# Two weightings and a last scaling of the second norms on GpSimd instead of VectorE

## The chip, the cores and the metric

The kernel runs on the eight cores of one Trainium2 chip. Each core computes two of the sixteen images and nothing is exchanged between cores. The time is the device time of the slowest core, in microseconds.

## The reference

The input x has 16 images of 56 by 56 tokens with 32 channels. What is computed, in order:

```
x = x + window_attention(group_norm(x))          # 7x7 windows, shifted by 3, 4 heads
t = x as 3136 tokens an image
u = (t - mean(t)) / sqrt(var(t) + 1e-5)           # over the 32 channels of a token
t = t + token_attention(u)
t = t + experts((t - mean(t)) / sqrt(var(t) + 1e-5))

token_attention(u):
    sim = softmax(cosine similarities / 0.5, rows) + softmax(the same, columns)
    y = u - 0.1 * sim @ u
    return (y - mean(y)) / sqrt(var(y) + 1e-6) * ln_w + ln_b
```

This case is about what stands between the mix `sim @ u` and the experts. Both norms there run over 32 channels: the one inside token_attention, with its weights ln_w and ln_b, and the one ahead of the experts. Here they are together called the second norms.

## The kernel before

Tokens lie on the partitions: 25 tiles of 128 tokens with 32 channels for each image, so that one image is an array of 128x800 in float32 (`un[:, i]`, `yt[:, i]`, `t_tm[:, i]`, `sq[:, i]`), and a value for each token is 128x25 (`ssq`, `half`, `inv`, `dev`, `total`, `mean`). `t2` and `u2` hold both images with the image inside the tile, so writing one image into them skips 32 channels at a time.

The kernel has three blocks, one after the other: `window_attention`, `token_attention`, `gates_experts`. In a block each engine has a program of its own, written out by hand, and engines wait for each other by semaphores. At the end of a block all engines meet. Nothing plans the order: it is the order of the calls in each engine's program.

The end of `token_attention` is what the change touches. VectorE's program ends (L1537 to L1551) with, for each image i:

- `add_mix(i)` (L1448): adds the mix to `un`; step 1 of the counter `n_dve[i]`. For image 1 the mix is first transposed out of PSUM (`turn_mix(1)`, L1443 and L1444). Every token of `un` has mean zero already, and so has the mix of such tokens, so this norm needs no centring.
- `spread_mixed(i)` (L1454 to L1458): sum of the squares over channels, then a multiplication and addition on 25 columns (`half`), then a reciprocal. The squares and the root are ScalarE's (`squares`, `root`).
- `weighted(i)` (L1462): `yt = un * ln_w`, the 32 weights repeated over the tiles.
- `scaled(i)` (L1468, L1471): `yt` times the root, then `t2 = t + yt`.
- `second_centre(i)` (L1475 to L1479): sum over channels, mean, subtraction into `yt`.
- `second_spread(i)` (L1483 to L1487) as the first one, again with ScalarE's squares and root.
- `second_scaled(i)` (L1491): `u2 = yt` times the root.

The images take turns, so that one image's pass stands where the other waits for ScalarE. `n_dve[i]` counts image i's passes on VectorE, `n_act[i]` ScalarE's four steps for it. GpSimd's last work in the block is at L1572, where it adds `ln_b` to `t_tm`.

TensorE has nothing to compute during the norms. It runs filler products (`idle_products`, L109: a 128x128 matrix by 512 columns, the result unused), some after each listed step of `n_dve` (L1288 to L1291).

In `gates_experts` TensorE first transposes chunks of `u2` (L1824), VectorE copies them out of PSUM (L1682), TensorE multiplies them by the gates' weights (L1813).

Of the kernel before, what the change touches and what calls it, by code (L numbers as in the profile page):

```python
# [8 lines left out]
ALU = mybir.AluOpType  # L9
AX = mybir.AxisListType  # L10
# [6 lines left out]
BATCH, HW, C = 16, 56, 32  # L17
IMAGES = BATCH // CORES
# [894 lines left out]
def token_attention(nc, d, res):  # L913

    with ExitStack() as ctx:  # L915
        sb = lambda name, shape, dt=F32: ctx.enter_context(nc.sbuf_tensor(name, shape, dt))
        sem = lambda name: ctx.enter_context(nc.semaphore(name))
# [59 lines left out]
        hi1_in, parts_in, turn_mm, turn_act, turn_dve = sem("b_hi1_in"), sem("b_parts_in"), sem("b_turn_mm"), sem("b_turn_act"), sem("b_turn_dve")  # L977
        right_in, sd_done, back_done, un_done = sem("b_right_in"), sem("b_sd_done"), sem("b_back_done"), sem("b_un_done")

        n_half = sem("b_n_half")  # L980
        n_dve, n_act = [sem(f"b_n_dve{i}") for i in range(IMAGES)], [sem(f"b_n_act{i}") for i in range(IMAGES)]
        block = ctx.enter_context(nc.Block())

# [84 lines left out]
        def by_channel(m, tiles=range(TILES)):  # L1068
            return m[:, None, :].broadcast_to([128, len(tiles), C])
# [35 lines left out]
        def _(pe):  # L1105
# [179 lines left out]

            pe.wait_ge(y_turned, 3)
            idle_products(pe, psum[:, 0], ident16, 4)
            for i, step, count in ((1, 1, 3), (0, 2, 3), (0, 4, 2), (0, 5, 3), (1, 2, 3), (1, 4, 1), (0, 6, 3), (0, 7, 3), (1, 5, 3), (0, 8, 3),  # L1288
                                   (0, 9, 3), (1, 6, 3), (1, 7, 3), (0, 10, 3), (0, 12, 2), (1, 8, 3), (1, 9, 3), (0, 13, 3), (1, 10, 3), (1, 12, 2)):
                pe.wait_ge(n_dve[i], step)  # L1290
                idle_products(pe, psum[:, 0], ident16, count)  # L1291

        @block.scalar
        def _(act):
            def sums_group(i, s):
                t, k, c0, w = S_GROUPS[s]
                m = rows_of(t)
                if s in KEPT:
                    free_slot(act, i, s)
                    out = slot(i, s)[0:m, 0:w]  # L1300
                elif s in FIRST_ODD:
                    out = e_sums[i][0:m, c0:c0 + w]
                else:
                    out = e_last[0:m, 0:w]
                src = bank_of(JOB["s", i, s])[0:m].rearrange("p a n -> p (a n)")[:, 0:w]
                act.activation(out, src, ACT.Exp, scale=2 / XSCALE ** 2,  # L1306
                               accum_out=sums[0:m, i, t, k:k + 1]).then_inc(job_out, 1)

            def probabilities(n, c):
                m = rows_of(n % TILES)  # L1310
                if c == 0 and n >= P_BUFS:
                    act.wait_ge(f_mm, n - P_BUFS + 1)
                    act.wait_ge(w_done, n - P_BUFS + 1)
                if c == 0 and n == P_BUFS - 1:
                    act.wait_ge(halves_mm, 2 * IMAGES)
                act.activation(prob[n % P_BUFS][0:m, c * GR:(c + 1) * GR].rearrange("p (a n) -> p a n", a=2),  # L1316
                               bank_of(JOB["p", n, c])[0:m, :, 0:CH], ACT.Exp, scale=2 / XSCALE ** 2).then_inc(job_out, 1)

            def rows_out(i):
                act.wait_ge(halves_mm, 2 * (i + 1))  # L1320
                act.wait_ge(own_mm, i + 1)
                if i:
                    act.wait_ge(col_st, 128 * i)
                    act.wait_ge(rs_done, i)
                act.copy(row_sb[:], row_banks[:, :, 0:CH + 64]).then_inc(rows_ev, 1)

            def log_sums(i):
                act.wait_ge(rs_done, i + 1)
                if i:
                    act.wait_ge(rp, i)  # L1330
                act.activation(r_log[:], r_sum[:], ACT.Ln, scale=1 / PSCALE).then_inc(ln_done, 1)

            def weights_out(g):

                tiles = GROUPS[g]
                k = g - g // len(WEIGHT_GROUPS) + 1
                act.wait_ge(z_done, k)
                if g >= Z_SETS:
                    act.wait_ge(y_mm, GROUPS[g - Z_SETS][-1] + 1)
                act.copy(z16[:, g % Z_SETS, 0:len(tiles), :], z_set[:, (k - 1) % Z_SETS, 0:len(tiles), :]).then_inc(z_act, 1)  # L1340

            def mix_out():
                act.wait_ge(z_mm, 1)
                at = 0
                for k in range(2):
                    w = C * len(Y_SPLIT[k])
                    act.activation(y_out[:, at:at + w], y_banks[:, k, 0:w], ACT.Copy, scale=-MIX / (PSCALE * YSCALE)).then_inc(y_ev, 1)  # L1347
                    at += w

            def squares(i, k):  # L1350

                act.wait_ge(n_dve[i], (1, 9)[k])
                act.activation(sq[:, i], (un, yt)[k][:, i], ACT.Square).then_inc(n_act[i], 1)

            def root(i, k):
                act.wait_ge(n_dve[i], (4, 12)[k])
                act.activation(dev[:, i], inv[:, i], ACT.Sqrt).then_inc(n_act[i], 1)

            act.wait_ge(turn_mm, BY_ACT + 1)
            act.copy(*turned_chunk(BY_ACT)).then_inc(turn_act, 1)  # L1360
            act.wait_ge(const, 3)
            for j, (kind, a, b) in enumerate(JOBS):
                act.wait_ge(job_mm, j + 1)
                if kind == "s":
                    sums_group(a, b)
                    if (a, b) == (1, 3):
                        rows_out(0)
                    if (a, b) == (1, last_group(12)):
                        log_sums(0)
                else:  # L1370
                    probabilities(a, b)
                    if (a, b) == (0, NGR - 1):
                        rows_out(1)
                    if (a, b) == (8, NGR - 1):
                        log_sums(1)

                    for g, tiles in enumerate(GROUPS):
                        if len(tiles) > 1 and (a, b) == (min(tiles[-1] + 3, IMAGES * TILES - 1), 1 if tiles[-1] + 3 < IMAGES * TILES else NGR - 1):
                            weights_out(g)
                    if (a, b) == (TILES + 2, NGR - 1):  # L1380
                        mix_out()
            act.preload_act_table_set(SQRT_SET)
            squares(0, 0)
            squares(1, 0)
            root(0, 0)
            root(1, 0)
            squares(0, 1)
            root(0, 1)
            squares(1, 1)
            root(1, 1)  # L1390

        @block.vector
        def _(dve):
# [63 lines left out]
                dve.wait_ge(n_dve[i], 3)  # L1457
                dve.reciprocal(inv[:, i], half[:, i]).then_inc(n_dve[i], 1)  # L1458

            def weighted(i):  # L1460
                dve.wait_ge(n_dve[i], 1)
                dve.tensor_tensor(yt[:, i], un[:, i], by_channel(ln_w), ALU.mult).then_inc(n_dve[i], 1)  # L1462

            def scaled(i):
                c = yt[:, i]
                dve.wait_ge(n_dve[i], 5)
                dve.wait_ge(n_act[i], 2)
                dve.tensor_tensor(c, c, spread(dev, i), ALU.mult).then_inc(n_dve[i], 1)  # L1468
                dve.wait_ge(n_dve[i], 6)
                dve.wait_ge(t_ready, 1)  # L1470
                dve.tensor_tensor(t2[:, :, i, :], t_tm[:, i], c, ALU.add).then_inc(n_dve[i], 1)  # L1471

            def second_centre(i):
                dve.wait_ge(n_dve[i], 7)
                dve.tensor_reduce(total[:, i], t2[:, :, i, :], AX.X, ALU.add).then_inc(n_dve[i], 1)  # L1475
                dve.wait_ge(n_dve[i], 8)
                dve.tensor_scalar(mean[:, i], total[:, i], 1 / C, None, ALU.mult).then_inc(n_half, 1)
                dve.wait_ge(n_half, i + 1)
                dve.tensor_tensor(yt[:, i], t2[:, :, i, :], spread(mean, i), ALU.subtract).then_inc(n_dve[i], 1)  # L1479

            def second_spread(i):
                dve.wait_ge(n_act[i], 3)
                dve.tensor_reduce(ssq[:, i], sq[:, i], AX.X, ALU.add).then_inc(n_dve[i], 1)  # L1483
                dve.wait_ge(n_dve[i], 10)
                dve.tensor_scalar(half[:, i], ssq[:, i], 1 / C, 1e-5, ALU.mult, ALU.add).then_inc(n_dve[i], 1)
                dve.wait_ge(n_dve[i], 11)
                dve.reciprocal(inv[:, i], half[:, i]).then_inc(n_dve[i], 1)  # L1487

            def second_scaled(i):
# [48 lines left out]
            turn_mix(1)  # L1538
            add_mix(1)
            spread_mixed(0)  # L1540
            weighted(0)
            spread_mixed(1)
            scaled(0)
            weighted(1)
            second_centre(0)
            scaled(1)
            second_spread(0)
            second_centre(1)
            second_scaled(0)
            second_spread(1)  # L1550
            second_scaled(1)  # L1551

# [1 line left out]
        def _(pool):  # L1554
# [15 lines left out]
            for m in prob:  # L1570
                pool.memset(m[:, N:], 0.0).then_inc(pads, 1)
            pool.tensor_tensor(t_tm[:].rearrange("p b t c -> p (b t) c"), t_tm[:].rearrange("p b t c -> p (b t) c"),  # L1572
                               ln_b[:, None, :].broadcast_to([128, IMAGES * TILES, C]), ALU.add).then_inc(t_ready, 1)


CHUNKS = [(4 * k, min(4 * k + 4, TILES)) for k in range(-(-TILES // 4))]
# [404 lines left out]
```

## Time and profile before

| | |
|---|---|
| median of 3 runs | 455.12 us (454.93 to 455.51) |
| the profiled execution | 454.63 us, span 452.8 us (cores 450.3 to 452.8) |
| TensorE busy | 402.0 us (89%) |
| VectorE busy | 345.7 us (76%) |
| ScalarE busy | 329.0 us (73%) |
| GpSimd busy | 58.7 us (13%) |
| second norms | about 401 to 424 us |

The span goes from the first to the last instruction of the slowest core; the device time of that execution is 1.8 us longer. Shares of busy time are averages over stages with different limits. In the rows a line number L... is that of kernel.py, PE is TensorE, PEld its loading of weights, DVE VectorE, ACT ScalarE, POOL GpSimd. The program's names in the rows are those of tiles: `parts` stands for `sq` and `yt`, `b_tok` for the values of 128x25, `t` and `u` for `t_tm` or `t2` and `un` or `u2`.

### The profile page before, as it was taken

To read this page: it belongs to the slowest core of one execution; us is meant where nothing else is said; L and a number is where in the kernel's file an instruction comes from. 1 tells how busy PE (TensorE), PEld (TensorE's weight loads), DVE (VectorE), ACT (ScalarE), POOL (GpSimd) and SP (SyncE) were. 2 spreads that over 40 slices of the span, in tenths; PEclk is the share of its full clock that TensorE was granted. 3 is DMA by queue.
4 is the path that set the end of the run, shared out by engine and by line. 5 is a ranking of instruction groups with operands and counts; after the bars stand their busy time and mean duration, and the time that the engine had idled before them with its cause. 6 is when DMAs were issued, how large, how long until landed. Compare 5 with 4: busy or idle time off the path is not lost. (4 is left out here: it accounts for less than half of the span.)

```text
span 452.8 us, 8647 instructions; the slowest of 8 cores (450.3 to 452.8 us)
## 1 busy us (share of the span) xinstructions
PE 402.0 (89%) x3512; PEld 176.9 (39%) x3512; DVE 345.7 (76%) x427; ACT 329.0 (73%) x562; POOL 58.7 (13%) x64
## 2 busy tenths in 40 slices
PE   0599999988789898889999999998999999978895
PEld 0367877865442122212323332322233333322353
DVE  2566687796567540555799999999999999999771
ACT  2319778686569999999999888886998988531441
POOL 0674643220163000000000000000000000000000
PEclk9999999999889999999999999999999999999998
DMA  7000000000010000000000000000000000000001
GB/s 186 0 0 3 1 3 0 3 1 0 4 39 16 0 1 3 2 0 3 2 2 1 4 1 0 1 1 1 2 0 1 1 2 1 1 0 0 2 2 74
DMA packets 2064, 4.17 MB, mean 9 GB/s; under 512 B 600, under 2 KB 1160, under 8 KB 2024
## 3 DMA queue, kind: packets, MB, share of 16 engines
q1 hardware_dynamic: 1480, 2.95, 2.3%
q10 hardware_dynamic: 544, 0.66, 0.5%
q8 instruction: 28, 0.46, 0.4%
q14 instruction: 12, 0.10, 0.1%
HBM read 2.13 MB, written 0.84 MB: 7 GB/s over the span
## 5 line engine op out<-in xcount | busy, mean ns | idle before, releaser
L1401 DVE SCALAR_TENSOR_TENSOR b_wid<-b_prob 128x3136 f16<-128x3136 f32 (+1 forms) x50 | 168.2, 3417 | 3.6 <-ACT b_prob L1316 3.6
L1316 ACT ACTIVATE b_prob<-b_psum 128x784 f32<-128x784 f32 (+1 forms) x200 | 152.6, 827 | 23.2 <-PE b_psum L1111 11.7
L1190 PE MATMUL b_psum<-b_prob,b_u_sc 128*32 128x384 f32 (+3 forms) x800 | 86.2, 506 | 1.8 <-ACT b_y_out L1347 1.1
L1111 PE MATMUL b_psum<-right,left 99*128 99x392 f16 (+1 forms) x400 | 85.3, 332 | 1.6 <-ACT b_prob L1316 1.3
L1306 ACT ACTIVATE b_wid<-b_psum 128x1088 f32<-128x1088 f32 (+12 forms) x72 | 73.2, 1026 | 10.4 <-PE b_psum L1120 9.8
L1111 PEld LDWEIGHTS b_psum<-right,left 99*128 99x128 f16 (+1 forms) x400 | 30.4, 98 | 81.3 <-ACT b_prob L1316 65.8
L1120 PE MATMUL b_psum<-right,left 96*128 96x512 f16 (+8 forms) x188 | 47.0, 356 | 11.5 <-ACT b_wid L1306 7.8
L1031 DVE TENSOR_TENSOR b_prob<-b_wid,b_prob 128x1344 f32<-128x1344 f32 (+12 forms) x16 | 17.6, 1119 | 25.7 <-ACT b_wid L1306 25.6
L1670 POOL MEMSET c_gate<- 96x64 f32 x1 | 0.1, 148 | 283.5 <-POOLq L915 283.5
L1120 PEld LDWEIGHTS b_psum<-right,left 96*128 96x128 f16 (+1 forms) x188 | 13.3, 99 | 51.2 <-ACT b_wid L1306 35.6
L1157 PE MATMUL b_psum<-b_wid,b_ones 128*32 128x392 f32 (+16 forms) x256 | 33.2, 429 | 0.1
L1031 DVE TENSOR_TENSOR b_e_sum<-b_wid,b_e_sum 128x1344 f32<-128x1344 f32 (+12 forms) x16 | 20.7, 1314 | 14.5 <-ACT b_wid L1306 14.3
L335 PE MATMUL a_ps_s<-a_k_heads,a_q_pair 64*98 64x196 f32 x128 | 27.7, 362 | 3.4 <-DVE a_k_heads L648 2.7
L664 DVE TENSOR_TENSOR a_prob<-a_ps_s,a_bias 98x784 f32<-98x784 f32 x16 | 15.4, 962 | 19.2 <-PE a_ps_s L335 19.0
L1190 PEld LDWEIGHTS b_psum<-b_prob,b_u_sc 128*32 128x32 f32 (+1 forms) x800 | 19.2, 108 | 26.9 <-issue 23.1
L285 POOL TENSOR_TENSOR a_prob<-a_prob,a_peak 98x784 f32<-98x784 f32 x15 | 22.5, 1502 | 35.3 <-DVE a_peak L668 35.2
L1208 PE MATMUL b_psum<-b_wid,b_z 128*32 128x416 f16 (+5 forms) x400 | 24.9, 334 | 1.4 <-ACT b_z L1340 1.2
L335 PEld LDWEIGHTS a_ps_s<-a_k_heads,a_q_pair 64*98 64x98 f32 x128 | 21.3, 176 | 8.2 <-issue 4.6
L109 PE MATMUL b_psum<-ident 128*128 128x512 f16 x75 | 19.5, 382 | 3.9 <-DVE b_y_tm L1444 1.2
L374 PE MATMUL a_ps_o<-a_prob_t,a_v_mask 98*64 98x49 f32 x512 | 18.2, 224 | 1.9 <-ACT a_prob_t L530 1.9
L552 ACT ACTIVATE a_prob<-a_prob 98x784 f32<-98x784 f32 x16 | 13.8, 860 | 8.1 <-POOL a_prob L285 8.0
L530 ACT COPY a_prob_t<-a_ps_t 98x784 f32<-98x784 f32 x16 | 13.0, 812 | 8.0 <-PE a_ps_t L355 7.7
(287 smaller groups left out, 457.7 us busy)
## 6 DMA issues: line engine op xcount, KB each, us to landing
a_x_cm<-x SPq DMA_DIRECT2D x1, 784.0 KB, 7.0
right<-left SPq DMA_DIRECT2D x3, 196.0 KB, 3.2
w_sb<-w SPq DMA_DIRECT2D x2, 256.0 KB, 7.5
out<-d_o_all SPq DMA_DIRECT2D x1, 512.0 KB, 2.9
pack<-c_pack ACTq DMA_DIRECT2D x1, 374.0 KB, 9.1
out<-d_o_all SPq DMA_DIRECT2D x1, 288.0 KB, 3.1
b_col_dram<-b_row_sb SPq DMA_DIRECT2D x14, 1.5 KB
pack<-c_pack ACTq DMA_DIRECT2D x1, 131.0 KB, 7.3
```

Of the source, the lines that this page charges most:

```text
L109: pe.matmul(bank, ident16[:], ident16[:, None, :].broadcast_to([128, 4, 128]), start=True, stop=True)
L285: pool.tensor_tensor(s, s, peak[:, u % 2, :, None].broadcast_to([P2, NWIN * 2, L]), ALU.subtract).then_inc(sub_done, 1)
L335: end = pe.matmul(ps_s[0:P2, i // 2, i % 2 * 2 * P2:(i % 2 + 1) * 2 * P2], q_pair[n % 2][s, w].rearrange("p i l -> p (i l)"), k_heads[n % ...
L1031: eng.tensor_tensor(total, new, total, ALU.add).then_inc(added, 1)
L1111: end = pe.matmul(out[:, a, :], left[i][0:rows, t * 128:t * 128 + m], right[i][0:rows, n0 + a * h:n0 + (a + 1) * h], start=True, stop=True)
L1120: end = pe.matmul(bank[0:m, a, 0:h], left[i][0:K_S, t * 128:t * 128 + m], right[i][0:K_S, c0 + a * BANK:c0 + a * BANK + h], start=True, st ...
L1157: end = pe.matmul(row_banks[q * C:(q + 1) * C, k, a:b], ones[:], slot(i, s)[:, CH * x + a - c0:CH * x + b - c0], start=t == 0 and a == 0, ...
L1190: end = pe.matmul(y_banks[q * C:(q + 1) * C, k, 0:w], u_sc[0:m, i, t, :], group_columns(prob[n % P_BUFS][0:m], q, k), start=t == 0, stop=F ...
L1208: end = pe.matmul(y_banks[q * C:(q + 1) * C, k, 0:C * len(tiles)], z16[0:m, g % Z_SETS, n - GROUPS[g][0], :], group_columns(wid[n % W_BUFS ...
L1306: act.activation(out, src, ACT.Exp, scale=2 / XSCALE ** 2, accum_out=sums[0:m, i, t, k:k + 1]).then_inc(job_out, 1)
L1316: act.activation(prob[n % P_BUFS][0:m, c * GR:(c + 1) * GR].rearrange("p (a n) -> p a n", a=2), bank_of(JOB["p", n, c])[0:m, :, 0:CH], ACT ...
L1401: dve.scalar_tensor_tensor(wid[n % W_BUFS][0:m, 0:N], p, PSCALE * C1 / C2, p, ALU.add, ALU.mult, accum_out=w_sum[0:m, n:n + 1]).then_inc(w ...
```

## The change

The two calls of `weighted` and the call of `second_scaled(0)` are taken out of VectorE's program and GpSimd gets the three passes. It does the weighting of image i once `n_dve[i]` has reached 1, and the last scaling of image 0 once ScalarE's fourth step of image 0 is done and image 1's subtraction (`n_dve[1]` at 8) too. `scaled(i)` now waits for the new counter `weighted`. As the weighting no longer counts in `n_dve`, all later steps have numbers lower by one, in ScalarE's waits and in the list of TensorE's filler products, which has also become shorter and has another order.

```diff
-            for i, step, count in ((1, 1, 3), (0, 2, 3), (0, 4, 2), (0, 5, 3), (1, 2, 3), (1, 4, 1), (0, 6, 3), (0, 7, 3), (1, 5, 3), (0, 8, 3),
-                                   (0, 9, 3), (1, 6, 3), (1, 7, 3), (0, 10, 3), (0, 12, 2), (1, 8, 3), (1, 9, 3), (0, 13, 3), (1, 10, 3), (1, 12, 2)):
+            for i, step, count in ((1, 1, 3), (0, 2, 3), (0, 4, 2), (1, 2, 3), (1, 4, 1), (0, 5, 3), (0, 6, 3), (0, 7, 3), (0, 8, 3), (1, 5, 3),
+                                   (1, 6, 3), (0, 9, 3), (0, 11, 2), (1, 7, 3), (1, 8, 3), (1, 9, 3), (1, 11, 2)):
                 pe.wait_ge(n_dve[i], step)
                 idle_products(pe, psum[:, 0], ident16, count)
...
-            def weighted(i):
-                dve.wait_ge(n_dve[i], 1)
-                dve.tensor_tensor(yt[:, i], un[:, i], by_channel(ln_w), ALU.mult).then_inc(n_dve[i], 1)
-
             def scaled(i):
                 c = yt[:, i]
-                dve.wait_ge(n_dve[i], 5)
+                dve.wait_ge(weighted, i + 1)
                 dve.wait_ge(n_act[i], 2)
                 dve.tensor_tensor(c, c, spread(dev, i), ALU.mult).then_inc(n_dve[i], 1)
...
             spread_mixed(0)
-            weighted(0)
             spread_mixed(1)
             scaled(0)
-            weighted(1)
             second_centre(0)
             scaled(1)
             second_spread(0)
             second_centre(1)
-            second_scaled(0)
             second_spread(1)
             second_scaled(1)
...
+            for i in range(IMAGES):
+                pool.wait_ge(n_dve[i], 1)
+                pool.tensor_tensor(yt[:, i], un[:, i], by_channel(ln_w), ALU.mult).then_inc(weighted, 1)
+            pool.wait_ge(n_act[0], 4)
+            pool.wait_ge(n_dve[1], 8)
+            pool.tensor_tensor(u2[:, :, 0, :], yt[:, 0], spread(dev, 0), ALU.mult).then_inc(u2_done, 1)
```

## Rows read from the trace of the kernel before

**Rows 1.** The cores: span and mean granted TensorE clock of core 2.
```profile
core 2: 452.8 us, clock 0.988
```

**Rows 2.** VectorE in order of time, 401 to 424 us: start, duration, line, operation, tiles, [idle before].
```profile
401.69 0.98 DVE L1448 SCALAR_TENSOR_TENSOR u<-b_y_tm,u 128x800 f32<-128x800 f32 x1
403.45 0.62 DVE L1443 STREAM_TRANSPOSE b_y_tm<-b_psum 128x416 f32<-128x416 f32 x1 [0.77 <-PE b_psum L1219]
...
404.56 0.99 DVE L1448 SCALAR_TENSOR_TENSOR u<-b_y_tm,u 128x800 f32<-128x800 f32 x1
405.47 0.98 DVE L1454 TENSOR_REDUCE b_tok<-parts 128x25 f32<-128x800 f32 x1
406.49 0.18 DVE L1456 TENSOR_SCALAR b_tok<-b_tok 128x25 f32<-128x25 f32 x1
...
406.93 0.93 DVE L1462 TENSOR_TENSOR parts<-u,late_sb 128x800 f32<-128x800 f32 x1
407.78 0.97 DVE L1454 TENSOR_REDUCE b_tok<-parts 128x25 f32<-128x800 f32 x1
...
410.19 0.99 DVE L1471 TENSOR_TENSOR t<-t,parts 128x800 f32<-128x800 f32 x1
411.10 0.98 DVE L1462 TENSOR_TENSOR parts<-u,late_sb 128x800 f32<-128x800 f32 x1
412.00 0.98 DVE L1475 TENSOR_REDUCE b_tok<-t 128x25 f32<-128x800 f32 x1
...
418.71 0.99 DVE L1479 TENSOR_TENSOR parts<-t,b_tok 128x800 f32<-128x800 f32 x1
419.62 0.98 DVE L1491 TENSOR_TENSOR u<-parts,b_tok 128x800 f32<-128x800 f32 x1
420.64 0.99 DVE L1483 TENSOR_REDUCE b_tok<-parts 128x25 f32<-128x800 f32 x1
421.66 0.18 DVE L1485 TENSOR_SCALAR b_tok<-b_tok 128x25 f32<-128x25 f32 x1
...
422.48 0.99 DVE L1491 TENSOR_TENSOR u<-parts,b_tok 128x800 f32<-128x800 f32 x1 [0.29 <-ACT b_tok L1357]
```

**Rows 3.** ScalarE in order of time, the squares of image 1.
```profile
419.73 0.87 ACT L1353 ACTIVATE parts<-parts 128x800 f32<-128x800 f32 x1 [1.86 <-DVE parts L1479]
```

**Rows 4.** GpSimd, then VectorE ahead of it, in order of time, 128 to 142 us.
```profile
128.76 1.53 POOL L1567 TENSOR_TENSOR u<-u,b_back 128x800 f32<-128x800 f32 x1 [10.39 <-DVE b_back L1509]
130.39 2.21 POOL L1569 TENSOR_SCALAR b_u_sc<-u 128x800 f32<-128x800 f32 x1
132.57 1.54 POOL L1567 TENSOR_TENSOR u<-u,b_back 128x800 f32<-128x800 f32 x1
...
136.63 3.60 POOL L1572 TENSOR_TENSOR t<-t,late_sb 128x1600 f32<-128x1600 f32 x1
...
128.46 0.15 DVE L1509 TENSOR_TENSOR b_back<-b_inv_sd,longest 128x2 f32<-128x2 f32 x1
```

**Rows 5.** VectorE in order of time: two passes beside GpSimd's.
```profile
132.58 1.55 DVE L1515 COPY gate_w<-late_sb 32x16 f32<-32x16 f32 x1
...
136.98 4.60 DVE L1031 TENSOR_TENSOR b_e_sum<-b_wid,b_e_sum 128x1280 f32<-128x1280 f32 x1 [2.65 <-ACT b_wid L1306]
```

**Rows 6.** Groups by line and shape, VectorE, 136.5 to 141.55 us: busy, mean ns | idle.
```profile
L1031 DVE TENSOR_TENSOR b_e_sum<-b_wid,b_e_sum 128x1344 f32<-128x1344 f32 x1 | 1.5, 1543 | 0.0
```

**Rows 7.** Stretches: length, busy PE, PEld, DVE, ACT, POOL, granted clock, DMA share, GB/s.
```profile
118.00:122.00 4.00, 2.29 (x23) 1.47 (x21) 1.76 (x4) 2.18 (x3) 0.38 (x2) 0.94 0.03 8
122.00:124.00 2.00, 2.00 (x13) 1.36 (x12) 0.69 (x1) 1.12 (x2) 0.00 (x0) 0.50 0.00 0
420.00:424.00 4.00, 2.87 (x13) 0.88 (x12) 3.07 (x5) 1.08 (x3) 0.20 (x3) 1.00 0.00 0
424.00:430.00 6.00, 5.51 (x75) 3.23 (x74) 4.63 (x8) 3.66 (x7) 0.13 (x1) 1.00 0.00 1
```

**Rows 8.** TensorE in order of time, the filler products of the norms begin.
```profile
404.59 3.18 PE L109 MATMUL b_psum<-ident 128*128 128x512 f16 x12 [1.21 <-DVE b_y_tm L1444]
```

More of the change, by code:

```diff
@@ L978, in token_attention @@
         right_in, sd_done, back_done, un_done = sem("b_right_in"), sem("b_sd_done"), sem("b_back_done"), sem("b_un_done")
-        n_half = sem("b_n_half")
+        n_half, weighted, u2_done = sem("b_n_half"), sem("b_weighted"), sem("b_u2_done")
         n_dve, n_act = [sem(f"b_n_dve{i}") for i in range(IMAGES)], [sem(f"b_n_act{i}") for i in range(IMAGES)]
@@ L1350, in squares @@
             def squares(i, k):
-                act.wait_ge(n_dve[i], (1, 9)[k])
+                act.wait_ge(n_dve[i], (1, 8)[k])
                 act.activation(sq[:, i], (un, yt)[k][:, i], ACT.Square).then_inc(n_act[i], 1)
             def root(i, k):
-                act.wait_ge(n_dve[i], (4, 12)[k])
+                act.wait_ge(n_dve[i], (4, 11)[k])
                 act.activation(dev[:, i], inv[:, i], ACT.Sqrt).then_inc(n_act[i], 1)
@@ L1458, in spread_mixed @@
                 dve.reciprocal(inv[:, i], half[:, i]).then_inc(n_dve[i], 1)
-            def weighted(i):
-                dve.wait_ge(n_dve[i], 1)
-                dve.tensor_tensor(yt[:, i], un[:, i], by_channel(ln_w), ALU.mult).then_inc(n_dve[i], 1)
             def scaled(i):
                 c = yt[:, i]
-                dve.wait_ge(n_dve[i], 5)
+                dve.wait_ge(weighted, i + 1)
                 dve.wait_ge(n_act[i], 2)
                 dve.tensor_tensor(c, c, spread(dev, i), ALU.mult).then_inc(n_dve[i], 1)
-                dve.wait_ge(n_dve[i], 6)
+                dve.wait_ge(n_dve[i], 5)
                 dve.wait_ge(t_ready, 1)
@@ L1473, in second_centre @@
             def second_centre(i):
+                dve.wait_ge(n_dve[i], 6)
+                dve.tensor_reduce(total[:, i], t2[:, :, i, :], AX.X, ALU.add).then_inc(n_dve[i], 1)
                 dve.wait_ge(n_dve[i], 7)
-                dve.tensor_reduce(total[:, i], t2[:, :, i, :], AX.X, ALU.add).then_inc(n_dve[i], 1)
-                dve.wait_ge(n_dve[i], 8)
                 dve.tensor_scalar(mean[:, i], total[:, i], 1 / C, None, ALU.mult).then_inc(n_half, 1)
@@ L1483, in second_spread @@
                 dve.tensor_reduce(ssq[:, i], sq[:, i], AX.X, ALU.add).then_inc(n_dve[i], 1)
+                dve.wait_ge(n_dve[i], 9)
+                dve.tensor_scalar(half[:, i], ssq[:, i], 1 / C, 1e-5, ALU.mult, ALU.add).then_inc(n_dve[i], 1)
                 dve.wait_ge(n_dve[i], 10)
-                dve.tensor_scalar(half[:, i], ssq[:, i], 1 / C, 1e-5, ALU.mult, ALU.add).then_inc(n_dve[i], 1)
-                dve.wait_ge(n_dve[i], 11)
                 dve.reciprocal(inv[:, i], half[:, i]).then_inc(n_dve[i], 1)
```

## The prediction

> **What bounds the kernel now.** I read the cores first [rows 1]: core 2 is the slowest of the eight with 452.8 us, so it sets the time and I work on it. The chain of waits names only the last stage, so for the norms I took the order of time of VectorE between 401 and 424 us [rows 2]. There it runs nearly without a break: each pass of 128x800 elements takes 0.93 to 0.99 us and the next starts as it ends. The only idle times are 0.77 us ahead of the transposition at 403.45 and 0.29 us before the last scaling, which starts at 422.48. VectorE therefore sets the end of this stage, and the experts begin only when it is done: taking a pass off VectorE can move the end, unless something else is then late. GpSimd is idle there; its prices stand elsewhere in the trace [rows 4].
>
> **What is removed from VectorE.** Three passes, each read from the start of the pass that follows it, because the ends overlap the next start by some hundredths.
> - Weighting of image 0 (406.93): the sum of image 1 starts at 407.78, and would start where the weighting did, 0.85 us earlier.
> - Weighting of image 1 (411.10): the sum over image 0 starts at 412.00. But this pass also hid that the sum needs the addition issued just before it, which starts at 410.19 and ends at 411.18. Without it the sum can start at 411.21 (0.03 us for the wait between two passes), so 0.79 us are gained, not 0.90.
> - Last scaling of image 0 (419.62 to 420.60): the next pass, the sum of the squares of image 1, needs ScalarE's squares. Those start at 419.73 and end at 420.60 [rows 3], behind the subtraction that starts at 418.71. The sum starts at 420.64. It would do so with VectorE empty too: this removal is worth 0.04 us at the most, 0.02 in the sum. The square is what is late next.
>
> So 0.85 + 0.79 + 0.02 = 1.66 us, if GpSimd disturbs nobody.
>
> **What GpSimd's passes cost.** A pass of this kind and size, two inputs of 128x800 in float32 with the small factor spread inside each tile, took 1.53 us. The addition of ln_b, which repeats 32 channels over the tiles as the weighting does, took 3.60 us for 1600 columns, half of it 1.80. A scaling of 128x800 by a constant took 2.21 us [rows 4]. The weighting is nearest to the second: I take 1.80 us, bounds 1.53 and 2.21. The last scaling has the form of the first: 1.53, upper bound 2.21. GpSimd started 0.15 us after the VectorE pass it waited for (128.46 + 0.15 = 128.61, start 128.76) [rows 4]; I take 0.1 us, since start and end of such short passes blur.
>
> By the GPSIMD Engine Reference of the Trainium skill (section 3.1, Elementwise), a two-input pass of 2048 columns takes 4497 ns; in proportion 800 columns would be an estimated 1.76 us, and the sum below would be 0.89 in place of 0.85.
>
> **Who is held up by them.** The two engines stand in each other's way in this trace [rows 5]. A VectorE addition of 1280 columns out of SBUF, started beside GpSimd's 3.60 us pass, took 4.60 us, though one of 1344 columns alone took 1.54 [rows 6]: it ended at 141.58, 1.35 us after GpSimd's end (136.63 + 3.60 = 140.23), so it did its whole work after that. A copy of 16 columns, one input from SBUF, took 1.55 us beside GpSimd's pass of 132.57 to 134.11 [rows 4] and ended with it. So not only passes with two inputs wait: a small one with a single input did.
>
> The placing of the two weightings now decides.
> - Image 0: GpSimd starts at 401.69 + 0.98 + 0.1 = 402.77 and ends at 404.57. VectorE is idle to 403.45 and then transposes out of PSUM to 404.53. The addition of image 1, two inputs from SBUF, starts at 404.56: 0.01 us too early. A held pass of 800 columns ends some 0.85 us after the release (1.35 us for 1280, in proportion), here 405.42, not later than now, so nothing is lost. At 2.21 us the release is at 404.98 and the addition ends at 404.98 + 0.85 = 405.83, which is 0.28 late.
> - Image 1: GpSimd starts at 404.56 + 0.99 + 0.1 = 405.65 and ends at 407.45. VectorE sums image 0 meanwhile (405.47 to 406.45). That sum is covered, but behind it stands the small multiplication and addition on 25 columns at 406.49, SBUF to SBUF, one input, as the held copy. If it is held like the copy, it ends at 407.45 + 0.03 = 407.48 and not at 406.67: 0.81 us lost, and the reciprocal, the sum of image 1 and all that follows start that much later. Bounds: nothing, if so small a pass isn't held; 0.55 at 1.53 us; at 2.21 us for both weightings, the end is at 405.83 + 0.1 + 2.21 + 0.03 = 408.17, together 1.50 lost.
> - The last scaling: the subtraction of image 1 ends at 418.71 + 0.99 - 0.85 = 418.85, GpSimd runs from 418.95 to 420.48. VectorE's sum of squares starts at 419.79 and its small pass at 421.66 - 0.85 = 420.81, 0.33 us after GpSimd is done. At 2.21 us GpSimd would end at 421.16 and hold that pass by 0.35.
>
> For the small pass of 25 columns no row here shows an overlap. By the Trainium skill (SBUF — State Buffer, Who interferes with whom), copy and tensor_scalar can run in a mode that takes both of VectorE's ports, the second shared with GpSimd; and VectorE: DVE Perf Modes (Mode 2×_2P) lets an odd count in when source and destination match. By that rule the pass is held and the time is the forecast's; it is the rule that speaks against this change, as sums alone would be undisturbed.
>
> **The new waits.** GpSimd's queue holds nothing behind the three passes but the end of the block. VectorE's scaling of image 0 waits for the first weighting (404.57) and stands behind both spreads, so later than 407.8; that of image 1 waits for the second (407.45) and comes after 412: both are early. Nobody waits for the last scaling but the block's end, two microseconds later. No DMA is moved and SyncE's queue is untouched. TensorE's filler products fall from 59 to 50 (counted in the list of their waits, the first four included), and the ones behind image 0's last scaling go: after the three behind the subtraction (from 418.9; 12 took 3.18 us [rows 8], so three take 0.8) the next ones wait for the sum of squares, which ends at 419.79 + 0.99 = 420.78. That is a pause of about 1.1 us where now 1.21 us stand before 404.59 [rows 8], with another at the block's end soon after it, where the last products end about 1 us before the experts' first transpositions.
>
> **Sum.** 1.66 - 0.81 = 0.85 us gained. The profiled execution took 454.63 us (span 452.8, 1.8 around it), so it becomes 453.8. The median of the runs before, 455.12, is 0.49 above that execution; I carry this over: 455.12 - 0.85 = 454.27, **454.3 us**. That is 0.19% less, and about 0.2% (0.91 us) is what a measurement of this kernel can tell from no change. With both weightings at 1.53 us the gain is 1.66 - 0.55 = 1.11 (454.0), at 2.21 it is 0.16 less the last overlap's 0.35, a loss of 0.19 (455.3).
>
> **Rivals.**
> - *The small pass isn't held.* Then 1.66 us are gained: 453.5 us. For it: it may slip in before GpSimd's reads are under way or between them, as it lasts only 0.18 us. Against it: the copy in [rows 5], of 16 columns only, was held to the end. Chance 0.15.
> - *GpSimd is slower than the near rows*, towards 2.21 us for each pass, with overlaps at the addition of image 1 and at the last small pass: 455.0 to 455.3, about 455.1. Only a row of another operation speaks for it. Chance 0.1.
> - *TensorE's clock falls* (this one ends slower). The fewer products leave the two pauses above close together. From 118 to 122 us TensorE was busy 2.29 of 4 us and the granted clock stood at 0.50 from 122 to 124, while from 420 to 424, busy 2.87 of 4, it stayed at 1.00 [rows 7]. The last three products go from there, 0.8 us, and 2.1 of 4 is no more than it was in the earlier stretch. The experts' first stage then starts at 1.2 GHz in place of 2.4. There TensorE is busy 5.51 of 6 us (424 to 430) [rows 7], so each microsecond at half clock does about half the work: a fall that lasts 3 us of it costs 1.5 us. The end: 455.12 - 0.85 + 1.5 = 455.8 us, slower by 0.65. It decides if a late core falls for over 1.7 us of that stage; below that the gain survives. Against it: the whole stage is at 1.00 now, with a pause of the same length at 404. Chance 0.2.
>
> **How the numbers follow.** Forecast 0.55, the rivals 0.15, 0.1 and 0.2. The forecast's own spread (454.0 to 454.5 from the price of the weighting, and three tenths for the runs) lies on both sides of the limit of 0.91 us: I count 0.21 of its 0.55 as faster, 0.34 as same. Faster: 0.21 + 0.14 from the first rival = 0.35. Slower by over 0.91 us: a third of the clock rival and a little of the second, 0.09. Same: the remaining 0.56. The range leaves out one in ten on each side: 453.4 (a little under the case without a hold) to 455.7 (most of the clock rival).
>
> **What would show it.** Small pass of 25 columns in the first spread of image 0: near 1.0 us in place of 0.18, ending with GpSimd's second weighting (else near 0.18). GpSimd's passes 1.8, 1.8 and 1.5 us. The sum of squares of image 1 starting 2.02 us after the last subtraction's start, with about 1 us of idle VectorE ahead of it released by ScalarE. Granted clock 1.00 from 401 to 430 us; any 0.50 there is the third rival. From the start of the first addition of the mix (401.69) to the end of the last scaling (422.48 + 0.99 = 423.47): 21.78 us now, 20.93 by the forecast, 20.12 without a hold. The prediction is wrong if that stretch moves by another amount, or if it moves so and the end doesn't follow.

## The result and the profile after

| | before | after |
|---|---|---|
| median, both kernels timed in turn (20 executions each) | 455.22 us | 454.03 us |
| ratio, with its 95% interval | | 0.9975 [0.9968, 0.9982] |
| profiled execution | 454.63 us, span 452.8 us | 454.28 us, span 452.5 us |
| first addition of the mix to the end of the last scaling | 21.78 us | 20.98 to 21.00 us |

0.9975 of 455.22 us is 1.14 us less; the interval says 0.82 to 1.46 us less. A second measurement of the same pair, further down, gave 0.9973 [0.9964, 0.9981]. The forecast was 0.85 us less. Both kernels have executions that are some 40 us slower (one of 20 each here): a median counts them, a ratio and its interval leave them out.

VectorE of the changed kernel in order of time, as in [rows 2] (start, duration, line, operation, tiles, [idle before]). This is core 3, whose stage begins 0.95 us earlier than that of core 2 there:

```profile
400.74 0.98 DVE L1448 SCALAR_TENSOR_TENSOR u<-b_y_tm,u 128x800 f32<-128x800 f32 x1
402.50 0.62 DVE L1443 STREAM_TRANSPOSE b_y_tm<-b_psum 128x416 f32<-128x416 f32 x1 [0.77 <-PE b_psum L1219]
...
403.61 0.99 DVE L1448 SCALAR_TENSOR_TENSOR u<-b_y_tm,u 128x800 f32<-128x800 f32 x1
404.52 0.98 DVE L1454 TENSOR_REDUCE b_tok<-parts 128x25 f32<-128x800 f32 x1
405.54 1.07 DVE L1456 TENSOR_SCALAR b_tok<-b_tok 128x25 f32<-128x25 f32 x1
406.64 0.32 DVE L1458 RECIPROCAL b_tok<-b_tok 128x25 f32<-128x25 f32 x1
406.87 0.93 DVE L1454 TENSOR_REDUCE b_tok<-parts 128x25 f32<-128x800 f32 x1
407.83 0.18 DVE L1456 TENSOR_SCALAR b_tok<-b_tok 128x25 f32<-128x25 f32 x1
...
416.98 0.99 DVE L1475 TENSOR_TENSOR parts<-t,b_tok 128x800 f32<-128x800 f32 x1
418.91 0.99 DVE L1479 TENSOR_REDUCE b_tok<-parts 128x25 f32<-128x800 f32 x1 [0.94 <-ACT parts L1353]
...
420.75 0.99 DVE L1487 TENSOR_TENSOR u<-parts,b_tok 128x800 f32<-128x800 f32 x1 [0.29 <-ACT b_tok L1357]
```

And GpSimd in the same view, which had nothing there before:

```profile
401.81 1.88 POOL L1570 TENSOR_TENSOR parts<-u,late_sb 128x800 f32<-128x800 f32 x1 [260.83 <-DVE u L1448]
404.69 1.89 POOL L1570 TENSOR_TENSOR parts<-u,late_sb 128x800 f32<-128x800 f32 x1 [1.00 <-DVE u L1448]
418.12 1.53 POOL L1573 TENSOR_TENSOR u<-parts,b_tok 128x800 f32<-128x800 f32 x1 [11.55 <-DVE parts L1475]
```

Three things are to be seen. The multiplication and addition on 25 columns (L1456) takes 1.07 us at 405.54 and 0.18 us at 407.83: the first (L1456, 1.06 to 1.07 us on all eight cores) stands beside GpSimd's second weighting and ends 0.03 us after it (405.54 + 1.07 = 406.61; 404.69 + 1.89 = 406.58). The sums and the addition of image 1 are as long as before. And where the last scaling of image 0 stood, VectorE is now idle for 0.94 us and waits for ScalarE's squares, so the sum still starts 1.93 us behind the subtraction (418.91 - 416.98), as it did before (420.64 - 418.71, [rows 2]).

**The stage explains only a part of the end.** The cores of the changed kernel, as in [rows 1]:

```profile
core 0: 452.4 us, clock 0.982
core 1: 449.9 us, clock 0.988
core 2: 450.6 us, clock 0.978
core 3: 452.5 us, clock 0.982
core 4: 447.8 us, clock 0.996
...
core 7: 449.8 us, clock 0.990
```

I split each core's span into three: up to the first addition of the mix, the stage (to the end of the last scaling), and the tail behind it, which is the experts. Before, core 2: 401.69 + 21.78 + 29.4 = 452.8. After, core 3: 400.74 + 21.00 + 30.8 = 452.5. The stage is 0.78 us shorter, this core happened to begin it 0.95 us earlier, and its tail is 1.4 us longer. Core 2 of the changed kernel has a tail of 29.2 us with the same work. The granted clock tells them apart. Core 3 in windows (stretch, its length, TensorE busy and the number of its instructions, granted clock, DMA share, GB/s):

```profile
438.00:442.00 4.00, 4.00 (x46) 1.00 0.00 0
442.00:446.00 4.00, 3.89 (x51) 0.67 0.02 4
446.00:450.00 4.00, 1.88 (x34) 0.50 0.13 51
```

Core 2, which began the stage at 400.42:

```profile
442.00:446.00 4.00, 3.68 (x68) 1.00 0.02 4
446.00:450.00 4.00, 0.06 (x1) 0.72 0.53 205
```

On core 3 the clock falls from 2.4 to 1.2 GHz inside 442 to 446 us (at 443.4, 21.65 us behind the end of the stage), while the experts' last stages still need TensorE. On core 2 it falls at 447.7, 26.3 us behind the stage's end, when TensorE is nearly done. TensorE isn't idle before the earlier fall, but a part of what it runs there is small. Some of the groups of PE instructions of core 3, 438 to 446 us (line, operation, tiles, rows*columns of the weights, moving operand, count | busy us, mean ns | idle before):

```profile
L1841 PE MATMUL d_bank<-pack,t 128*64 128x128 f32 x16 | 2.9, 314 | 0.0
...
L1891 PE MATMUL d_ps_o<-d_hidden,w_sb 128*32 128x2 f32 x32 | 1.2, 172 | 0.0
L1886 PE MATMUL c_ps_l<-d_pooled,w_sb 128*128 128x8 f32 x8 | 1.1, 259 | 0.0
L109 PE MATMUL d_bank<-ident 128*128 128x512 f16 x3 | 0.8, 383 | 0.0
```

The products of 8 and 2 columns are 2.3 us of it, between products of 128 columns. In order of time the products of 2 columns end at 442.5, three fillers of 512 columns follow, and the fall comes at 443.4.

The same split over the eight cores of each profiled execution gives two sorts of tail: 29.2 to 29.4 us where the last fall stands 25 us or more behind the stage's end, and 30.7 to 31.1 us where it stands 21.1 to 21.7 us behind it. Before, four cores of eight had the long one, but not the three that began the stage last. After, three of eight have it, and two of these are the slowest cores (452.4 and 452.5 us).

### The profile page after: what moved, and what is told of

It is laid out like the page before. It is cut to its first block and busy times, and to the rows that moved or that the text cites. A ratio compares the mean times of both kernels' runs of the same rounds, so it can differ in the third digit from the quotient of the medians.

```text
span 452.5 us, 8630 instructions; the slowest of 8 cores (447.2 to 452.5 us)
## 1 busy us (share of the span) xinstructions
PE 400.0 (88%) x3503; PEld 175.9 (39%) x3503; DVE 343.2 (76%) x424; ACT 329.5 (73%) x562; POOL 64.2 (14%) x67
## 5 line engine op out<-in xcount | busy, mean ns | idle before, releaser
L1570 POOL TENSOR_TENSOR parts<-u,late_sb 128x800 f32<-128x800 f32 x2 | 3.8, 1884 | 261.8 <-DVE u L1448 261.8
L109 PE MATMUL b_psum<-ident 128*128 128x512 f16 x66 | 17.2, 382 | 5.4 <-DVE b_y_tm L1444 1.2
L374 PEld LDWEIGHTS a_ps_o<-a_prob_t,a_v_mask 98*64 98x64 f32 x512 | 16.9, 142 | 6.8 <-ACT a_prob_t L530 4.7
```

The lines of the kernel that those rows point to most:

```text
L374: end = pe.matmul(ps_o[image * 2 * C:(image + 1) * 2 * C, i * L:(i + 1) * L], v_mask[:, 2 * pair + image, 2 * (half * NWIN // 2 + i) + hp, :],
```

## The experiments

**1. Is the small pass held because its source lies in SBUF?** The sum goes to PSUM and the pass reads it there.

```diff
-                dve.tensor_reduce(ssq[:, i], sq[:, i], AX.X, ALU.add).then_inc(n_dve[i], 1)
+                first_sum = psum[:, 5, i * TILES:(i + 1) * TILES]
+                dve.tensor_reduce(first_sum, sq[:, i], AX.X, ALU.add).then_inc(n_dve[i], 1)
...
-                dve.tensor_scalar(half[:, i], ssq[:, i], 1 / C, 1e-6, ALU.mult, ALU.add).then_inc(n_dve[i], 1)
+                dve.tensor_scalar(half[:, i], first_sum, 1 / C, 1e-6, ALU.mult, ALU.add).then_inc(n_dve[i], 1)
```

> The changed kernel, but the first sum of squares of each image is written to PSUM, and the small pass of 25 columns (times 1/32 plus 1e-6) reads it from there. Nothing else differs, and GpSimd's second weighting still runs beside it. Theory A (the small pass is held because both its operands lie in SBUF, so that it needs what GpSimd has): it now takes about 0.2 us and not 1.07, and the stretch from the first addition of the mix to the end of the last scaling falls from 20.99 to about 20.11 us; against the kernel before (21.78) that is 1.67 us less, the end at about -0.37%. Theory B (any pass of VectorE behind the sum waits for GpSimd's pass there, wherever it reads): the small pass still takes about 1.07 us, the stretch stays at 20.99.

VectorE of this kernel in order of time, core 1:

```profile
405.86 0.99 DVE L1455 TENSOR_REDUCE b_psum<-parts 128x25 f32<-128x800 f32 x1
406.88 0.18 DVE L1457 TENSOR_SCALAR b_tok<-b_psum 128x25 f32<-128x25 f32 x1
407.10 0.32 DVE L1459 RECIPROCAL b_tok<-b_tok 128x25 f32<-128x25 f32 x1
```

GpSimd beside it, in the same view:

```profile
406.02 1.89 POOL L1571 TENSOR_TENSOR parts<-u,late_sb 128x800 f32<-128x800 f32 x1 [0.99 <-DVE u L1448]
```

The pass took 0.18 us in the middle of that weighting. So the hold is real, hangs on the source being in SBUF, and costs 0.86 us: the stage fell from 20.99 to 20.13 us, and to within 0.02 us of that on every core. By the Trainium skill the mode that takes both of VectorE's ports needs its operands in SBUF (VectorE: DVE Perf Modes, Mode 2×_2P). Outside such modes an instruction with at most one SBUF input does not contend with GpSimd (SBUF — State Buffer, Who interferes with whom). The 0.18 us agree with both.

But the kernel took 455.61 us against 455.41 for the one before, timed beside it, ratio 1.0005 [0.9995, 1.0014]. The 0.86 us were there, and yet by the ratios (1.0005 against 0.9975) the end came 1.4 us later than in the changed kernel. The slowest cores of the profiled execution are 0, 1 and 6; core 6 in windows:

```profile
438.00:442.00 4.00, 4.00 (x51) 1.00 0.00 0
442.00:446.00 4.00, 4.00 (x42) 0.58 0.02 4
446.00:450.00 4.00, 3.48 (x54) 0.50 0.00 0
```

All three fell 20.2 to 20.3 us behind the stage's end and had tails of 31.7 to 31.8 us; the other five had 29.2 to 29.3 us. That is the long tail of above, longer still as the fall comes 1.4 us earlier behind the stage's end. It makes the theory for what follows, the clock's place (theory D in the expectations; in theory S the length of the stage alone counts): the end depends on whether the late cores' clock falls some 20 to 22 us behind the norms, during or shortly behind the experts' small products, and the length of the norms shifts where it falls.

**2 and 3. Each half undone.** Image 1's weighting goes back to VectorE (`dve.tensor_tensor(yt[:, 1], un[:, 1], by_channel(ln_w), ALU.mult)` ahead of `second_centre(0)`); in the other kernel, image 0's last scaling goes back.

```diff
             second_centre(1)
+            second_scaled(0)
             second_spread(1)
...
-            pool.wait_ge(n_act[0], 4)
-            pool.wait_ge(n_dve[1], 8)
-            pool.tensor_tensor(u2[:, :, 0, :], yt[:, 0], spread(dev, 0), ALU.mult).then_inc(u2_done, 1)
```

> The changed kernel with the weighting of image 1 back on VectorE, where it was (behind image 0's addition); GpSimd keeps image 0's weighting and image 0's last scaling. Theory A (the second weighting on GpSimd gives 0.79 us and takes 0.88 by holding the small pass): the small pass is back at 0.18 us and the stretch is 20.99 + 0.79 - 0.88 = 20.90 us, so a little shorter although VectorE has a pass of 0.98 us more. Theory C (the small pass is slow for another reason, such as its place right behind the sum, and the weighting's removal is worth its whole pass): 21.8 us.

> The changed kernel with the last scaling of image 0 back on VectorE; GpSimd keeps both weightings. Theory A (VectorE waits for ScalarE's squares of image 1 there anyway): the stretch is 21.00 to 21.03 us against 20.99, the time that of the changed kernel within what can be told. Theory C (each pass taken off VectorE counts): 20.99 + 0.98 = 21.97 us.

VectorE of the kernel with the weighting back, core 5, has no hold at the first small pass:

```profile
406.80 0.18 DVE L1456 TENSOR_SCALAR b_tok<-b_tok 128x25 f32<-128x25 f32 x1
```

The stage took 20.87 to 20.88 us, so it is 0.11 us shorter than in the changed kernel although VectorE has a pass more: moving image 1's weighting does not gain 0.79 us but costs 0.11, as the hold (0.86) takes more than the pass gives (20.88 - 20.13 = 0.75). The time was 453.88 us, ratio 0.9968 [0.9955, 0.9980], not to be told from the changed kernel. With the scaling back the stage took 20.97 to 20.99 us and the kernel 454.05 us, ratio 0.9969 [0.9958, 0.9981]. VectorE of that kernel in order of time shows why:

```profile
418.24 0.99 DVE L1475 TENSOR_TENSOR parts<-t,b_tok 128x800 f32<-128x800 f32 x1
419.15 0.98 DVE L1487 TENSOR_TENSOR u<-parts,b_tok 128x800 f32<-128x800 f32 x1
420.17 0.99 DVE L1479 TENSOR_REDUCE b_tok<-parts 128x25 f32<-128x800 f32 x1
```

The sum starts 1.93 us behind the subtraction with the pass between them, as without it. Moving that pass is worth nothing. The whole gain of the stage is image 0's weighting: 21.78 - 20.88 = 0.90 us, of which image 1's takes 0.11 back.

**4. Do the fillers keep the clock up?** The changed kernel without the loop of fillers in the norms.

```diff
-            for i, step, count in ((1, 1, 3), (0, 2, 3), ...
-                pe.wait_ge(n_dve[i], step)
-                idle_products(pe, psum[:, 0], ident16, count)
```

> The changed kernel without the 46 filler products that wait for steps of the norms (the first four stay). This prices the rival of the clock. Expected by it: the stretch of the norms stays at 20.99 us, the granted clock falls to 0.50 in it on all cores, and the experts' first stage starts at half clock, which costs 1 to 2 us of the tail behind the norms (now 29.2 us on cores where the clock falls last, 30.7 to 31.1 on the others): slower than the kernel before or equal to it. If the fillers do nothing: stretch, tail and time as in the changed kernel.

460.69 us, ratio 1.0123 [1.0107, 1.0139]. Core 0 in windows, as above:

```profile
409.00:424.00 15.00, 0.11 (x1) 0.50 0.00 0
424.00:434.00 10.00, 9.55 (x75) 0.50 0.00 1
434.00:444.00 10.00, 10.00 (x54) 0.54 0.01 2
```

The stage stayed at 20.96 to 20.99 us; the tail became 36.1 to 36.5 us, about 7 us longer than the short one. Without fillers TensorE stands at 1.2 GHz until well into the experts. A clock lost in the norms costs far more than the 1 to 2 us I gave it. The 50 that the change keeps do their work: the changed kernel shows 1.00 from 401 to 430 us on all eight cores.

**5 and 6. Shorter chains.** First ScalarE takes the root of the variance itself, with the constant as its bias, and VectorE only the reciprocal; so the small pass is gone, and with it what was held. Then, besides, the centring becomes one pass, `scalar_tensor_tensor(yt, total, -1/C, t2, mult, add)`. Both have the order and fillers adapted.

```diff
-                dve.tensor_scalar(half[:, i], ssq[:, i], 1 / C, 1e-6, ALU.mult, ALU.add).then_inc(n_dve[i], 1)
...
-                act.activation(dev[:, i], inv[:, i], ACT.Sqrt).then_inc(n_act[i], 1)
+                act.activation(inv[:, i], ssq[:, i], ACT.Sqrt, bias=eps[:, k:k + 1], scale=1 / C).then_inc(n_act[i], 1)
```

> The changed kernel without any small pass of the spreads: ScalarE takes the root of sum/32 + eps (eps from a tile) and VectorE's reciprocal follows, where multiplication and addition came first, then the reciprocal, then the root. Image 1's first reciprocal stands between image 0's scaling and its addition, image 0's last one in the idle time before image 1's sum of squares; 55 filler products instead of 50, six of them in that idle time. Stretch of the norms by the rows of the changed kernel: first sums to first scaling 2.3 in place of 3.75, the reciprocal behind it 0.23, 0.53 and 0.21 less in the second spreads, together about 19.0 us against 20.99 and 21.78. Theory S (the stretch alone counts): 2.8 us less than the kernel before, -0.62%. Theory D (the end depends too on where the clock falls in the experts): so far the tail was 29.2 us where a core's last fall came 25 us or more behind the norms' end, and 30.7 to 31.8 where it came 20.2 to 21.7 behind; the cores that reach the mix last (401 to 402 us) had a fall 40.4 us behind the mix's first addition, or, where that lay too near the norms' end, at 47.2 to 47.7. With 19.0 the first lands 21.4 behind the end, inside that zone: tail 30.7 to 31 on the late cores, the kernel only 1.2 to 1.6 us faster than before.

> As e4_root_first, and the mean isn't computed by a pass of its own: the centring takes the sum over channels times -1/32 plus the token in one pass with two inputs. Two small passes of 0.21 us go: stretch about 18.55 us. Theory S: 3.2 us less than the kernel before, -0.71%. Theory D: the fall that stands 40.4 us behind the mix lands 21.9 us behind the end of the norms, at the edge of the zone seen (20.2 to 21.7); if it is outside, the late cores have a tail of 29.2 and the gain is whole, if inside, they have 30.6 and it is 1.8 us.

The stage fell to 19.04 and 18.61 us, 1.95 and 2.38 us below the changed kernel; the times were 453.02 us (0.9953 [0.9941, 0.9965]) and 452.12 us (0.9930 [0.9918, 0.9942]). The second beats both kernels. Against the kernel before, the first gives 2.1 us (1.6 to 2.7 by its interval) for a stage that is 2.74 us shorter, between the two theories: the stage alone said 2.8, the clock's place 1.2 to 1.6. The second gives 3.2 us (2.6 to 3.7) for 3.17 us, as the stage alone said. In its profiled execution all eight tails were long all the same (30.7 to 31.6 us; in the first six of eight, 30.9 to 32.0). For that case the clock's place had forecast a gain of 1.8 us, and this missed. Its slowest core (450.4 us against 452.8 before) had a stage 3.17 us shorter and a tail 2.1 us longer, but began the stage at 400.3 us, 1.4 us earlier than that of the kernel before; why is not shown. Four of its cores also show that the last fall isn't all: their clock fell 20.7 to 20.8 us behind the stage's end, was back 3.4 us later and fell for good only 27.6 us behind it, and their tails were 30.7 us.

**7. The other sign.** The kernel before with one idle pass of VectorE more in the norms, behind the second weighting. It writes nothing that is read.

```diff
+            dve.tensor_tensor(y_tm[:, 0], un[:, 1], by_channel(ln_w), ALU.mult)
```

> The kernel before with one idle pass of VectorE more behind the second weighting: the weighting of image 1 once again, into a tile that nobody reads. The stretch goes from 21.78 to about 22.7 us. Theory S: 0.9 us slower, +0.2%. Theory D: the norms' end moves later against the moments at which the clock falls; if another of these moments then comes 20.2 to 21.7 us behind the end, the late cores' tail goes from 29.2 to 30.7 or more and the kernel is 2 to 3 us slower, +0.5%.

Ratio 1.0046 [1.0031, 1.0061], from four executions of 456.68 to 457.75 us, so 2.1 us for a pass that lengthened the stage by 0.90 us (22.68). Seven of eight tails were long, 31.0 to 31.9 us. The clock's place had forecast 2 to 3 us, the stage alone 0.9: before, the late cores had 29.2 to 29.4 us.

**8. The changed kernel again,** beside 5 to 7.

> The changed kernel itself, beside the others on the same chip. Stretch 20.99 us, small pass held for 1.07 us, on every core. By theory S it is 0.79 us faster than the kernel before (0.9983); by theory D the gain can be larger or smaller, as the late cores had a fall 40.4 us behind the mix, 19.4 behind the norms' end, outside the zone, and so the tail of 29.2 us; the runs so far gave 0.9975.

453.72 us, ratio 0.9973 [0.9964, 0.9981]. Seven tails of 29.2 to 29.4 us, the latest core among them, one of 30.9.

**9. Take the fall away.** If the place of the fall is what ate experiment 1's gain, then more work for TensorE in the experts should make that kernel faster. Three fillers go ahead of the wait for the hidden layer:

```diff
+            idle_products(pe, banks[3][:], ident16, 3)
             pe.wait_ge(h_done, 1)
```

> e1_psum_sum with three more filler products in the experts, between the tokens that are turned behind the first expert product and the wait for the hidden layer: about 19.5 to 20.2 us behind the norms' end, in the part where TensorE runs products of 8 and 2 columns. They cost at most 0.65 us (3 of 0.22) on the path. Theory D (the gain of 0.87 us in the norms is lost because on the late cores the clock falls in that part, tail 31.75 instead of 29.2 us): the fall 20.2 us behind the end goes, the tail is 29.4 to 29.9 on all cores, the kernel about 1.7 to 2 us faster than e1 and 1.5 to 2 us faster than the kernel before although TensorE does more. Theory F (the longer tail has another cause, and the clock follows it): the tail becomes longer by up to 0.65 us, the kernel slower than e1.

453.92 us against 455.37 before, ratio 0.9971 [0.9960, 0.9981]; experiment 1 had 1.0005. The stage was 20.13 us in both. Core 3, the latest, in windows:

```profile
438.00:442.00 4.00, 4.00 (x43) 1.00 0.00 0
442.00:446.00 4.00, 3.89 (x68) 1.00 0.02 4
446.00:450.00 4.00, 1.21 (x35) 0.90 0.25 100
```

No core fell before 25.8 us behind the stage, and all tails were 29.9 to 30.1 us: the three products cost 0.75 us on every core and save up to 1.8 us on those that fell. A rival that put the loss of experiment 1 on the PSUM tile or on the order of the norms falls: both are unchanged here. Nor is it one execution alone. The mean granted clock of the slowest core was 0.969 or less, or 0.980 to 0.981, in each of the eleven executions of experiment 1 that its ratio counts (0.980 on cores 1 and 6 above), and 0.989 to 0.990 in each of the seven here.

**10 to 12. The same for the fast kernel and the changed one.** Three fillers in the kernel of experiment 6, two in it, and three in the changed kernel.

> e5_no_mean with the same three filler products. There the tails were 30.7 to 31.55 us on all cores. Theory D: 29.4 to 29.9 on all cores, about 1.3 us faster than e5 (452.1), some 450.8. Theory F: 0 to 0.65 us slower than e5.

> e5_no_mean with two filler products there instead of three: 0.22 us less than e10 if two are enough to hold the clock, with tails of 31 on some cores if not.

> The changed kernel with the three filler products. Its late cores had no fall there (tail 29.2), only some of the others (30.7 to 31). Theory D: the mean over the cores falls by some 0.1 to 0.3 us, but the slowest core, which sets the time, gets the up to 0.65 us of the fillers: the time is the changed kernel's or up to 0.6 us more.

The expectations of 10 and 12 missed, and 11 did no better. With three the fast kernel took 452.70 us (0.9943 [0.9931, 0.9955]), with two 452.51 us (0.9926 [0.9909, 0.9943]); neither can be told from 0.9930 without. Seven tails came down to 29.7 to 30.1 us, but one core in each fell all the same, 21.2 and 21.5 us behind the stage, with 32.0 and 32.3 us. These cores did not set the time: the slowest ones had tails of 29.95 us where experiment 6 had 31.5, but began the stage at 401.65 and 402.40 us where those of experiment 6 began at 400.0 and 400.3. So the clock's place explains the tails of these kernels and not their times. The changed kernel with three took 455.36 us, ratio 0.9998 [0.9987, 1.0008]: 1.1 us slower than without (0.9998 against 0.9973 and 0.9975). Its late cores had short tails already, so 0.8 us is the price of the products (its latest core's tail 30.15 us, against 29.37 in experiment 8); one core fell, with 32.2 us. The rest of the 1.1 us is not accounted for. The fillers are no remedy; in experiment 9 they serve as the test of the cause.

## Why the prediction came out as it did

- *What goes* (0.85 + 0.79 + 0.02 = 1.66). Borne out: 21.78 - 20.13 = 1.65 us in experiment 1, where nothing is held; by experiment 2 it is 0.90 for image 0's weighting and 0.75 for image 1's. The wait for ScalarE's squares came as forecast, and experiment 3 gave nothing for the last scaling. Only the 2.02 us from the last subtraction to the sum of squares was misread: [rows 2] say 420.64 - 418.71 = 1.93, and 1.93 it stayed.
- *GpSimd's price.* I took 1.80 us for the weighting, it was 1.88 to 1.89; 1.53 for the scaling, it was 1.53. GpSimd started 0.09 us behind the VectorE pass (401.81 - 401.72), 0.1 was taken.
- *The hold.* Right in kind and place: the pass ended with GpSimd. The pass took 0.89 us more than its 0.18, where 0.81 was forecast, as the weighting was longer than taken. Experiment 1 takes the hold away and gets 0.86 us back.
- *The stage.* 20.93 us forecast, 20.99 measured, 20.12 without the hold, 20.13 measured. The addition of image 1 was covered.
- *The clock.* 1.00 from 401 to 430 us, as forecast; the two pauses close together did no harm. The rival was put in the wrong place: the clock falls late in the experts, which [rows 7] end before, and not in their first stage. Its price, 1.5 us, is near what a fall there costs (1.5 to 2.8 us), but far from the 7 us of a clock that is lost in the norms (experiment 4).
- *The step that failed* is the last one of the sum, from the stage to the end ("so it becomes 453.8", "I carry this over"), which took everything behind the last scaling as fixed. The stage moved by 0.79 us and the time, by the ratios, by 1.14 and 1.23 us in the two measurements. In the profiled pair alone the tail of the slowest core changed by +1.4 us. Experiments 1, 7 and 9 show this term to be as large as the gain itself: a stage shorter by 0.86 us than the changed kernel's made the time 1.4 us longer, one longer by 0.90 us than before cost 2.1, and extra work took 1.5 us off. So there is luck in the number. That 0.85 us lies within the interval of the first measurement (0.82 to 1.46), and just outside that of the second (0.86 to 1.64), owes something to the fact that the late cores of the changed kernel mostly have the short tail.

**What stays open.** That the surplus of 0.3 to 0.4 us over the stage is the clock's place too is likely but not shown for this pair: it lies at the edge of the interval. When the clock fell is known for one execution of each kernel; of the others there are each core's span and mean clock. In the profiled executions (experiment 4 and the kernels with added products aside) all 15 cores whose mean was 0.972 or less, or 0.980 to 0.982, had the long tail. The slowest core has such a mean in 21 of the 59 executions of the kernel before that stand beside the experiments, and in 6 of the 30 of the changed kernel. That points the way of the theory, but the two shares are too near each other to prove it. Against it stand experiments 6, 10 and 11, whose times it did not forecast. What makes one core begin the stage at 397 and another at 402 us was not tried; most of the late ones show two falls near 120 and 127 us, and the early ones none there. Nor is it settled why single cores fell in spite of the fillers in 10 to 12.

## What to carry to other kernels

Before giving GpSimd a pass, look at every VectorE instruction under it, the smallest too: a 25-column pass with one input lost more (0.86 us) than the 800-column pass that was taken away gave (0.75). A source in PSUM sets such a pass free, and a fold into ScalarE's root removes it. A pass that is moved pays only where its own successor isn't waiting for something else. And when a stage changes by less than a microsecond, split each core's span into the time ahead, the stage and the tail, and look where the granted clock falls in the tail, before you believe either a gain or its absence.

## What was unexpected of the hardware

- TensorE's clock falls from 2.4 to 1.2 GHz in the experts though TensorE has no pause there (4.00 of 4 us busy, 438 to 442 us, and 1.40 of 1.40 up to the fall at 443.4), during the products of 2 columns or up to 1 us behind them. With that fall the same experts take 30.7 to 32.0 us, without it 29.2 to 29.4.
- A stage 0.86 us shorter than the changed kernel's made the time 1.4 us longer, and three idle products more made the same kernel about 1.5 us faster.
- Two forms of a GpSimd product over 128x800 float32 differ: 1.88 us with 32 weights repeated over the tiles, 1.53 us with one value for each tile spread over its 32 channels.
